# Second layer norm of an attention and mixture-of-experts layer: GpSimd takes over one add of every other chunk, and the last chunk is finished in two halves

## What was changed

GpSimd adds the two loaded areas of chunks 0, 2, ..., 12 to each other, so VectorE has one add for those chunks and not two. On GpSimd the add for the next pair stands ahead of this pair's root, and this pair's root ahead of the pair before's normalising. The fallback of chunk 15 is written into two PSUM banks, two tiles in each; VectorE scales and adds it straight from PSUM, half a chunk at a time, each half with statistics, a root (on GpSimd, four columns before, two now), a shift and a store of its own. For chunk 15 ScalarE and VectorE each normalise one tile of a half; GpSimd normalises none.

```diff
-SINGLE = 2
+SINGLE = 1
-PAIRED = (CHUNKS - SINGLE) // 2
-ROOTS = [(2 * j, 2 * j + 2) for j in range(PAIRED)] + [(k, k + 1) for k in range(2 * PAIRED, CHUNKS)]
+PAIRED = (CHUNKS - 1 - SINGLE) // 2
+ROOTS = [(2 * j, 2 * j + 2) for j in range(PAIRED)] + [(k, k + 1) for k in range(2 * PAIRED, CHUNKS - 1)]
...
     @block.gpsimd
+        def add_second(j):
+
+            k = ROOTS[j][0]
+            pool.wait_ge(sum_load[k % RING_LOADS], 32 * (k // RING_LOADS + 1))
+            nc.gpsimd.tensor_tensor(loaded(k, 0), loaded(k, 0), loaded(k, 1), ALU.add).then_inc(second_added, 1)
...
-        for j in range(len(ROOTS)):
-            root(j)
+        add_second(0)
+        for j, (first, end) in enumerate(ROOTS):
+            if j + 1 < PAIRED:
+                add_second(j + 1)
+            root(j, slice(first * ST, end * ST))
             if j > 0:
                 for k in range(*ROOTS[j - 1]):
                     normalise(k, j - 1)
-        normalise(CHUNKS - 1, len(ROOTS) - 1)
+        normalise(CHUNKS - 2, len(ROOTS) - 1)
+        for half, ts in enumerate(HALVES):
+            root(len(ROOTS) + half, ts)
...
     @block.tensor
+            if k == CHUNKS - 1:
+                bank = last_banks[2 * t // ST]
...
     @block.scalar
-        keep_y(CHUNKS - 1)
-        for j in range(ROOTS[CHUNKS - BESIDE][0], CHUNKS):
+        for j in range(ROOTS[CHUNKS - BESIDE][0], CHUNKS - 1):
             normalise(j)
+        for half in range(2):
+            normalise_last(half)
...
     @block.vector
         def add_choices(k):
 
-            dve.wait_ge(sum_load[k % RING_LOADS], 32 * (k // RING_LOADS + 1))
             zb = z[:, tiles_of(k), 0:E]
-            step(vec.tensor_tensor(zb, zb, loaded(k, 0), ALU.add))
-            vec.tensor_tensor(zb, zb, loaded(k, 1), ALU.add).then_inc(sums_added, 1)
+            if k % 2 == 0 and k < 2 * PAIRED:
+                dve.wait_ge(second_added, k // 2 + 1)
+            else:
+                dve.wait_ge(sum_load[k % RING_LOADS], 32 * (k // RING_LOADS + 1))
+                step(vec.tensor_tensor(zb, zb, loaded(k, 1), ALU.add))
+            vec.tensor_tensor(zb, zb, loaded(k, 0), ALU.add).then_inc(sums_added, 1)
...
+        def last_half_y(half):
+
+            dve.wait_ge(last_y, half + 1)
+            for tile in range(HALVES[half].start, HALVES[half].stop):
+                t = tile - LAST_TILES
+                ins = vec.scalar_tensor_tensor(z[:, tile, 0:E], last_banks[half][:, t * P:(t + 1) * P],
+                                               over[:, tile:tile + 1], z[:, tile, 0:E], ALU.mult, ALU.add)
...
         for j, (first, end) in enumerate(ROOTS):
-            statistics(first, end)
+            for k in range(first, end):
+                add_choices(k)
+            statistics(tiles_in[j])
             if j > 0:
-                scale_and_shift(j - 1)
-        scale_and_shift(len(ROOTS) - 1)
+                scale_and_shift(j - 1, tiles_in[j - 1])
+        add_choices(CHUNKS - 1)
+        scale_and_shift(len(ROOTS) - 1, tiles_in[-1])
+        for half in range(2):
+            last_half_y(half)
+            statistics(HALVES[half])
+        for half in range(2):
+            scale_and_shift(len(ROOTS) + half, HALVES[half])
+            dve.wait_ge(shift2_done, len(ROOTS) + half + 1)
+            tile = HALVES[half].stop - 1
+            vec.tensor_scalar(result[:, tile, :], z[:, tile, 0:E], rstd[:, tile:tile + 1], shift2[:, tile:tile + 1],
+                              ALU.mult, ALU.add).then_inc(last_ready, 1)
```

More of the change, by code:

```diff
@@ L868 @@
 AHEAD = 15
-SINGLE = 2
+SINGLE = 1
 BESIDE = 12
-PAIRED = (CHUNKS - SINGLE) // 2
-ROOTS = [(2 * j, 2 * j + 2) for j in range(PAIRED)] + [(k, k + 1) for k in range(2 * PAIRED, CHUNKS)]
+PAIRED = (CHUNKS - 1 - SINGLE) // 2
+ROOTS = [(2 * j, 2 * j + 2) for j in range(PAIRED)] + [(k, k + 1) for k in range(2 * PAIRED, CHUNKS - 1)]
+LAST_TILES = (CHUNKS - 1) * ST
+HALVES = [slice(LAST_TILES, LAST_TILES + ST // 2), slice(LAST_TILES + ST // 2, LAST_TILES + ST)]
 RING_LOADS = 4
@@ L955, in feed_forward @@
     y_e = [y_ps, rank_ps]
+    last_banks = [tr_ps, rank_ps]
     def rank_bank(e):
@@ L994, in feed_forward @@
     stats2_done = sem("stats2_done")
+    second_added = sem("second_added")
+    last_y = sem("last_y")
+    last_ready = sem("last_ready")
     aggr2_done = sem("aggr2_done")
@@ L1043, in _ @@
                 n = k - STORE_LAG
[L1044 to L1047, removed]
+                if n < CHUNKS - 1:
+                    sp.wait_ge(out_ready, n + 1)
+                    sp.wait_ge(out_ready2, n + 1)
+                    sp.dma_start(out_view[n], result[:, tiles_of(n), :]).then_inc(out_out, 16)
+                else:
+                    for half, ts in enumerate(HALVES):
+                        sp.wait_ge(out_ready, n + 1 + half)
+                        sp.wait_ge(last_ready, 1 + half)
+                        sp.dma_start(out_view[n][:, half * (ST // 2):(half + 1) * (ST // 2), :], result[:, ts, :]
+                                     ).then_inc(out_out, 16)
+        sp.wait_ge(out_out, 16 * (CHUNKS + 1))
     @block.gpsimd
@@ L1075, in _, with root @@
                 gather(t + AHEAD)
-        def root(j):
-            first, end = ROOTS[j]
-            ts = slice(first * ST, end * ST)
+        def add_second(j):
+            k = ROOTS[j][0]
+            pool.wait_ge(sum_load[k % RING_LOADS], 32 * (k // RING_LOADS + 1))
+            nc.gpsimd.tensor_tensor(loaded(k, 0), loaded(k, 0), loaded(k, 1), ALU.add).then_inc(second_added, 1)
+        def root(j, ts):
             pool.wait_ge(aggr2_done, j + 1)
-            nc.gpsimd.tensor_tensor(rstd[:, ts], moments[:, ts, 1], minus_half[:, 0:(end - first) * ST], ALU.pow).then_inc(rstd2_done, 1)
+            nc.gpsimd.tensor_tensor(rstd[:, ts], moments[:, ts, 1], minus_half[:, 0:ts.stop - ts.start], ALU.pow
+                                    ).then_inc(rstd2_done, 1)
         def normalise(k, j):
@@ L1158, in layer2 @@
                                       start=(f == 0), stop=(f == FC - 1))
-            if t == ST - 1:
+            if k == CHUNKS - 1 and t % 2 == 1:
+                mm.then_inc(last_y, 1)
+            elif k < CHUNKS - 1 and t == ST - 1:
                 mm.then_inc(y_wr, 1)
@@ L1312, in _, with normalise_last @@
             gelus(EARLY + e, CAP, b1[:, e, :])
+        def normalise_last(half):
+            act.wait_ge(shift2_done, len(ROOTS) + half + 1)
+            tile = HALVES[half].start
+            nc.scalar.activation(result[:, tile, :], z[:, tile, 0:E], ACT.Identity,
+                                 scale=rstd[:, tile:tile + 1], bias=shift2[:, tile:tile + 1]).then_inc(out_ready, 1)
         root_of = [j for j, (first, end) in enumerate(ROOTS) for _ in range(first, end)]
@@ L1503, in add_choices, with statistics, scale_and_shift @@
         def add_choices(k):
-            dve.wait_ge(sum_load[k % RING_LOADS], 32 * (k // RING_LOADS + 1))
             zb = z[:, tiles_of(k), 0:E]
-            step(vec.tensor_tensor(zb, zb, loaded(k, 0), ALU.add))
-            vec.tensor_tensor(zb, zb, loaded(k, 1), ALU.add).then_inc(sums_added, 1)
+            if k % 2 == 0 and k < 2 * PAIRED:
+                dve.wait_ge(second_added, k // 2 + 1)
+            else:
+                dve.wait_ge(sum_load[k % RING_LOADS], 32 * (k // RING_LOADS + 1))
+                step(vec.tensor_tensor(zb, zb, loaded(k, 1), ALU.add))
+            vec.tensor_tensor(zb, zb, loaded(k, 0), ALU.add).then_inc(sums_added, 1)
             dve.wait_ge(sums_added, k + 1)
-            if k >= EARLY:
+            if EARLY <= k < CHUNKS - 1:
                 dve.wait_ge(y_rd, k + 1)
                 step(vec.tensor_tensor(zb, zb, y_fb[:, tiles_of(k), :], ALU.add))
[L1514 to L1518, removed]
-            step(ins)
-            for tile in range(first * ST, end * ST):
+        def last_half_y(half):
[4 more added lines that the diff above has]
+                                               over[:, tile:tile + 1], z[:, tile, 0:E], ALU.mult, ALU.add)
+            step(ins)
+        def statistics(ts):
+            for tile in range(ts.start, ts.stop):
+                ins = vec.bn_stats(stats2[:, tile, :], z[:, tile, 0:E])
+            step(ins)
+            for tile in range(ts.start, ts.stop):
                 ins = vec.bn_aggr(moments[:, tile, :], stats2[:, tile, :])
             step(ins)
-            ts = slice(first * ST, end * ST)
             vec.tensor_scalar(moments[:, ts, 1], moments[:, ts, 1], EPS, None, ALU.add).then_inc(aggr2_done, 1)
-        def scale_and_shift(j):
-            ts = slice(ROOTS[j][0] * ST, ROOTS[j][1] * ST)
+        def scale_and_shift(j, ts):
             dve.wait_ge(rstd2_done, j + 1)
@@ L1530, in scale_and_shift @@
                                      ).then_inc(shift2_done, 1)
+        tiles_in = [slice(first * ST, end * ST) for first, end in ROOTS]
         for j, (first, end) in enumerate(ROOTS):
-            statistics(first, end)
+            for k in range(first, end):
```

(6 more changed lines are left out.)

## What the kernel has to compute

```python
x = _layernorm(x + attention(x, w_qkv, w_out))
# router: top 2 of 8 experts per token, at most CAP rows for each expert; a token
# over capacity gets the fallback y_fb = gelu(x @ fw1 + fb1) @ fw2 + fb2
y = jnp.where(overflow[:, None], y_fb, y)
y = y.at[idx].add(y_e * (w_e[idx] * valid)[:, None])    # for each expert
x = _layernorm(x + y)

def _layernorm(x, axis=-1, eps=1e-05):
    m = jnp.mean(x, axis=axis, keepdims=True)
    v = jnp.var(x, axis=axis, keepdims=True)
    return (x - m) / jnp.sqrt(v + eps)
```

## Where the time went without the edit

| | us |
|---|---|
| median of 3 runs (lowest, highest) | 1009.9 (1007.58, 1010.37) |
| the profiled execution's own time | 1008.22 |
| its span | 1006.2 |
| busy in the span: PE, DVE, ACT, POOL | 953.1, 871.3, 706.1, 248.9 |
| first add of the second layer norm starts on DVE | 948.80 |
| last matmul of the fallback (chunk 15) ends | 990.86 |
| last normalising instruction on POOL ends | 1002.66 |

### Its profile

One profiled execution on the slowest core, in us unless ns is written; L12 is line 12 of the kernel. 1 busy time (PEld: TensorE's weight loads), 2 busy tenths in 40 slices (PEclk: granted clock), 3 DMA queues, 4 the chain that ended last, 5 costly groups with the idle time before them and its releaser, 6 DMA issues. The chain is left out here.

```text
span 1006.2 us, 18753 instructions
## 1 busy us (share of the span) xinstructions
PE 953.1 (95%) x6840; PEld 362.2 (36%) x6840; DVE 871.3 (87%) x1905; ACT 706.1 (70%) x1394; POOL 248.9 (25%) x272
## 2 busy tenths in 40 slices
PE   3969999999999999999999999999999889999993
PEld 1112323232333323332323333232322246678673
DVE  5969999999898999999999989999998479927697
ACT  2048878788787888787788878787878675344455
POOL 3002031322313030313122230303011000066376
PEclk8579999999999999999999999999999999999997
DMA  5743536355454635353545546353501070421475
GB/s 160 205 78 117 117 117 137 121 114 158 119 137 112 148 120 118 117 118 119 135 136 110 153 116 151 116 131 117 107 23 34 1 213 13 167 50 41 143 216 163
DMA packets 105084, 119.99 MB, mean 119 GB/s; under 512 B 14304, under 2 KB 85344, under 8 KB 104992
## 3 DMA queue, kind: packets, MB, share of 16 engines
q1 hardware_dynamic: 101008, 110.51, 40.9%
q0 software_dynamic: 2480, 6.64, 2.7%
q10 hardware_dynamic: 1504, 1.64, 0.5%
HBM read 61.86 MB, written 56.10 MB: 117 GB/s over the span
## 5 line engine op out<-in xcount | busy, mean ns | idle before, releaser
L700 DVE TENSOR_REDUCE neg_max<-max_ps 128x1 f32<-128x512 f32 x1024 | 650.1, 679 | 60.4 <-PE max_ps L455 54.1
L585 ACT ACTIVATE probs<-ring_ps 128x512 f32<-128x512 f32 x1024 | 540.4, 601 | 150.6 <-PE ring_ps L473 150.4
L455 PE MATMUL max_ps<-k_main,q_main 64*128 64x512 bf16 x1024 | 379.0, 393 | 12.3 <-DMA q_main<-qk_rows 11.0
L473 PE MATMUL ring_ps<-q_tail,k_tail 64*128 64x512 bf16 x1024 | 318.0, 378 | 9.1 <-DMA q_tail<-max_part 9.1
L463 PE MATMUL ring_ps<-q_main,k_main 64*128 64x512 bf16 x1024 | 308.7, 381 | 1.7 <-ACT probs L585 1.2
L484 PE MATMUL pv_ps<-probs,v_ones 128*32 128x512 f32 x2048 | 272.8, 605 | 0.8 <-ACT probs L585 0.8
L463 PEld LDWEIGHTS ring_ps<-q_main,k_main 64*128 64x128 bf16 x1024 | 70.0, 94 | 270.9 <-ACT probs L585 223.9
L455 PEld LDWEIGHTS max_ps<-k_main,q_main 64*128 64x128 bf16 x1024 | 95.8, 94 | 133.7 <-DVE neg_max L700 80.2
L473 PEld LDWEIGHTS ring_ps<-q_tail,k_tail 64*128 64x128 bf16 x1024 | 95.1, 95 | 25.3 <-DMA q_tail<-max_part 9.6
L365 POOL TENSOR_TENSOR z_stage<-z,attn_out 128x512 f32<-128x512 f32 x15 | 19.4, 1295 | 296.8 <-issue 274.4
L484 PEld LDWEIGHTS pv_ps<-probs,v_ones 128*32 128x32 f32 x2048 | 40.3, 108 | 79.5 <-ACT probs L585 49.0
(11 more groups left out here) (181 smaller groups left out, 814.0 us busy)
## 6 DMA issues: line engine op xcount, KB each, us to landing
qk_rows<-part SPq DMA_DIRECT2D x93, 384.0 KB, 3.3
q_main<-qk_rows SPq DMA_DIRECT2D x62, 256.0 KB
k_main<-qk_rows SPq DMA_DIRECT2D x62, 256.0 KB
sum_rows<-zero_row SPq DMA_DIRECT2D x16, 512.0 KB, 3.4
x1T<-sum_rows SPq DMA_DIRECT2D x32, 256.0 KB, 3.5
x_rows<-z SPq DMA_DIRECT2D x16, 272.0 KB, 3.4
z<-in_L_attn_x SPq DMA_DIRECT2D x16, 256.0 KB, 8.6
out<-y_fb SPq DMA_DIRECT2D x16, 256.0 KB, 2.5
```

What stands on the lines that cost most here:

```text
L455: nc.tensor.matmul(max_ps[:, n % BANKS, :], q_main[c][rows, pair, t * P:(t + 1) * P], k_main[c][rows, pair, :], start=True, stop=True).the ...
L473: nc.tensor.matmul(exp_bank(b, n), k_tail[c][rows_of(j % 2), 2 * g + j // 2, t * P:(t + 1) * P], q_tail[c][rows_of(j % 2), 2 * g + j // 2, ...
L585: nc.scalar.activation(probs[u % 2][:, j, :], exp_bank(b, n), ACT.Exp, scale=SCALE).then_inc(exp_done, 1)
L700: nc.vector.tensor_reduce(neg_max[pair // HP][:, parity_of(slot), pair % HP, t:t + 1], max_ps[:, n % BANKS, :], AX.X, ALU.max, negate=True ...
```

## Timing with the edit

The kernel needs nearly the same time, 0.45% less.

| | before | after |
|---|---|---|
| median of 12 runs, us (lowest, highest) | 1008.07 (1005.53, 1011.16) | 1003.88 (1001.94, 1007.16) |
| ratio, 95% interval | | 0.9955 (0.9942 to 0.9967) |
| profiled execution's own time, its span | 1008.22, 1006.2 | 1005.38, 1003.3 |

The account below looks back on a forecast made before the run. VectorE was taken to bound the stage, working without a gap. Of 5.1 us saved, 1.2 remained at pair 6 after waits on GpSimd; with GpSimd's tail and a smaller store, 0.7 us less: 1009.2 us, between 1006.4 and 1011.6.

Parts of the forecast that it names:

- VectorE's saving: Seven adds of 0.73 us leave VectorE, 5.1 us on the path: early pairs 5.5 to 4.8, late 7.1 to 6.4.
- the price of GpSimd's add: On GpSimd, each add taken over from VectorE was to cost 1.2 to 1.3 us.
- GpSimd's cycle of 6.0 us in the early pairs: Root 2.08 us, four tiles of 0.61 and one add make 6.0 us, so GpSimd paces pairs 2, 3 and 4.
- 1.3 us of idle VectorE before each of pairs 3 and 4: VectorE, needing GpSimd's add before a pair, was to idle some 1.3 us before each of these two pairs.
- the way to the other side: GpSimd's adds beside VectorE's take 1.7 us, four pairs lose 0.4 us each, the tail starts late: 1011.3 us.
- the start of the stage: GpSimd's first add was to start VectorE's stage about 0.6 us later.
- Pair 6's variances: Near the stage's end, forecast at about 991.0 us instead of 992.18, leaving 1.2 of the 5.1 us.
- the tail: GpSimd's last roots and tiles: 10.6 us to the last root, last tile near 1002.3; the half-size store may give 0.3.

## Review

### Why the prediction was wrong

I forecast 0.7 us less, within 0.3%; the kernel became 0.45% faster, which I had given a chance of 15%, and its 1003.88 us lie below the range that I gave. The forecast of 1009.2 us was counted from 1009.9, the median of three runs; twelve runs of the kernel before gave 1008.07. So 1.8 of the 5.3 us between forecast and result are the base, and the other 3.5 the gain.

In what follows a pair is two chunks that share one root (pair 0 is chunks 0 and 1), and "the six pairs" are the time from the variances of pair 0 to those of pair 6. Late pairs, from chunk 8 on, also add the fallback; early ones don't. VectorE's statistics are its first pass over the four tiles of a chunk for mean and variance.

**The main cause of the outcome.** VectorE set the pace of the stage. Seven of its adds of 0.7 us went to GpSimd, six of them in the six pairs, and they stayed nearly free because the same change put VectorE's eight statistics of a pair together, where GpSimd's adds and tiles run beside them without touching VectorE. With the adds and this grouping alone, the last chunk left whole, the ratio was 0.9960 (0.9945 to 0.9975), and six pairs took 33.9 us instead of 37.7, as in the full change. As a sum over the six pairs: taking the second add of every other chunk from VectorE and giving it to nobody brings 37.70 down to 32.92; the grouping brings it to 32.61; GpSimd's adds bring it back up to 33.88. With the grouping undone and everything else as changed it is 36.67, and the ratio 0.9988 (0.9973 to 1.0002): most of the gain is lost. The grouping alone, in the kernel before, took only 0.3 us off the six pairs.

**Right: VectorE's saving.** I had early pairs go from 5.5 to 4.8 us and late ones from 7.1 to 6.4. With no waits on GpSimd they measured 4.7 and 6.3.

**Right: the price of GpSimd's add,** 1.2 to 1.3 us forecast, 1.26 measured.

**Wrong: GpSimd's cycle of 6.0 us in the early pairs, and with it 1.3 us of idle VectorE before each of pairs 3 and 4.** This is the step that failed. The cycle measured 5.2 us and the two waits 0.6 and 0.5. I took four normalised tiles at their mean of 0.61 us, 2.4 us in all, as a property of the instruction; in the early pairs they took 1.73. The mean is over two cases. With the statistics interleaved, three tiles that began beside VectorE's adds took 0.87 to 0.95 us and the one beside statistics 0.44; four tiles take 1.7 us where all lie beside statistics and 2.2 to 3.1 where some meet adds. I had read the 0.44 us in the old trace, and used it only for the way to the other side. What put all four beside statistics is the grouping and VectorE's missing add together: the four tiles of an early pair took 2.7 us before, 2.2 with the grouping alone, 2.2 with the add taken from VectorE alone, and 1.7 with both. With both, VectorE's three adds last as long as a root (2.1 us each), and the statistics begin just when the root makes room for the tiles. I read the line of the diff that moves the statistics as a change of layout only.

**Wrong by size: the start of the stage.** I put it 0.6 us later; VectorE's first add began 6.9 us after the last scatter, 1.2 us later than before (5.7), as it waits for a whole add of GpSimd. The terms as I stated them, 5.1 less 0.6 less twice 1.3, leave 1.9 us and not the 1.2 that I gave; the 1.2 comes out only with the whole 1.3 us of that add. Pair 6's variances were forecast 1.2 us earlier on the clock of the kernel before and came 3.1 us earlier, counted from the last scatter. Of the 1.9 us between, 1.5 are the two waits.

**Wrong by size: the tail.** From the end of pair 6's variances to the last tile I forecast 11.3 us, 0.8 more than before; it took 10.2, 0.3 less. The last six tiles that GpSimd normalises took 2.58 us where I put 3.3: 0.43 us each, though VectorE's additions of the fallback straight from PSUM (0.6 us for two tiles) and its statistics ran beside them. The root of half a chunk (two columns) took 0.69 us where I put 1.0. From the last tile to the end of the span, with a store of half the size, it took 0.65 us less, not 0.3. The halves alone shorten the tail by 1.0 us, which the runs don't resolve (0.9994, 0.9981 to 1.0007).

**The way to the other side** was that adds of GpSimd beside VectorE's take 1.7 us. In the changed kernel they took 1.25 to 1.27. The collision exists: with the statistics interleaved, one add of GpSimd that began inside an add of VectorE took 1.56 us, and one add of VectorE that began behind one of GpSimd took 1.80 us instead of 0.69. The second is the costly one, and the grouping kept both off.

The Trainium skill's page "SBUF — State Buffer", section "Who interferes with whom", says that VectorE shares one pair of ports with GpSimd as an exclusive lock: a VectorE instruction with two inputs in SBUF, or in a 2-port mode, and a GpSimd instruction that reads SBUF don't run together, and whichever started first holds the other off until it ends. The trace agrees for the 128x512 adds: with the statistics interleaved VectorE's began 0.01 us after GpSimd's and took 1.80 us instead of 0.69. It agrees for the statistics, which have one input: all eight took 1.64 us beside a GpSimd add, and 1.64 in the kernel without one. It does not agree for the root, which reads two small inputs for 2.1 us while VectorE's adds beside it keep to 0.69; by the measurement a root holds nothing up for its length.

### What to carry to other kernels

When work is moved to GpSimd, its mean duration in the old trace is not its price in the new one: look up what VectorE runs beside each instance, and price it by that case. Put VectorE's instructions that don't collide (here the statistics) in one block, and let GpSimd's large reads fall into it; here the block was worth 2.8 us with the moved adds and 0.3 us without them. The block pays only where GpSimd's work really falls beside it: in the kernel before it made GpSimd's early tiles faster and the late ones slower. To read a gain of a few us in a kernel of a thousand, cut the trace at instructions that all variants have, since the time ahead of the stage and the landing of the first loads move by more than the effect.

### What the hardware showed that I had not expected

- An add of 128x512 on VectorE that started just behind one on GpSimd took 1.80 us instead of 0.69, while the GpSimd add kept its 1.25. One on GpSimd that started 0.26 us behind one on VectorE took 1.56 us, and VectorE's kept its 0.69.
- The small epsilon addition (128x8, one tensor input) on VectorE is held in the same way: 0.76, 0.65, 1.26 and 1.17 us instead of 0.17, each time until GpSimd's add ended. Statistics and their aggregation, also one input, were not held: 1.64 and 0.64 us beside such an add, as without it.
- GpSimd's tile of 128x128 took 0.44 us beside statistics and 0.87 to 0.98 where it began beside VectorE's adds; of VectorE's adds beside tiles some in turn went from 0.69 to 0.82 us.
- GpSimd's power took 2.08 us for 8 columns, 1.0 to 1.5 for 4 and 0.69 for 2, so a root of half a chunk is a way to shorten a tail.
